# Two-layer block on one Trainium2 core: a new rule for when attention's exponentials may start

### What does this kernel compute?

```python
s = _L0_attn_ref(xn, ...)            # softmax(q.k * scale + slope * distance) . v, then Wo
g = _silu(_L0_ffn_ref(xn, ...))      # top 128 tokens per expert, gelu MLP, weighted mean per token
x = x + s * g
xn = _layernorm(x)
s = _L1_attn_ref(xn, ...)            # a linear recurrence over time
g = _silu(_L1_ffn_ref(xn, ...))      # 2 of 8 experts per token and a shared expert
x = x + s * g
```

### Which lines change?

The limit of two chunks on the maxima's lead is gone. In its place every exponential n gets a number `ahead[n]`: it can't be emitted before that many maxima have been (or all of them). The number is at least the end of the exponential's own chunk plus 12 maxima, and, counted back from the later ones, such that between two exponentials no more than one max has to be made up. All sums and instructions on data stay as they are; only the order of steps in the list changes.

```diff
+MAX_PER_EXP, ROWS_LATER = 1.0, 12
...
+    ahead = [0.0] * (n_exp + 1)
+    for n in reversed(range(n_exp)):
+        ahead[n] = max(ahead[n + 1] - MAX_PER_EXP, min(n_max, first_max[quads[n // G][0] + 1] + ROWS_LATER))
...
-            if k <= quads[min(at["exp"] // G, len(quads) - 1)][0] + 2 and not (n == t.last_max[k] and at["turn_max"] < k - 1):
+            if not (n == t.last_max[k] and at["turn_max"] < k - 1):
                 options.append((t.vector - t.at, "max", n))
-        if at["exp"] < n_exp:
+        if at["exp"] < n_exp and (n >= ahead[at["exp"]] or n == n_max):
             options.append((t.scalar - t.at - EXP_FIRST, "exp", at["exp"]))
```

### Where does the old version spend its time?

The page is one execution under the profiler, slowest core; times in us unless marked ns, Lnnn a source line. Parts: engine busy times, 40 slices in busy tenths (PEclk is TensorE's granted clock), DMA queues, the critical chain, the costliest instruction groups (busy, mean ns, idle before and its releaser), DMA issues.

```text
span 849.8 us, 14596 instructions
## 1 busy us (share of the span) xinstructions
PE 709.6 (83%) x5094; PEld 359.4 (42%) x5094; DVE 606.4 (71%) x1353; ACT 450.6 (53%) x922; POOL 207.0 (24%) x211
## 2 busy tenths in 40 slices
PE   4418878888989979998989989999896889799980
PEld 1117323232232325464544433333333547699870
DVE  7624899899898856577684876878742496888724
ACT  4110333552836757764535437787775265387751
POOL 7900000000000273040404002000000057366770
PEclk9555668695987979998977959899999789599995
DMA  6998320101001011132413003000001401244435
GB/s 155 152 218 161 82 45 1 45 1 44 11 1 54 1 54 29 39 71 57 89 41 74 26 16 73 2 1 2 2 2 54 145 28 50 60 58 66 66 34 153
DMA packets 58946, 48.08 MB, mean 57 GB/s; under 512 B 5753, under 2 KB 52601, under 8 KB 58393
## 3 DMA queue, kind: packets, MB, share of 16 engines
q1 hardware_dynamic: 48122, 37.41, 18.1%
q0 software_dynamic: 10752, 9.73, 7.7%
HBM read 27.92 MB, written 19.00 MB: 55 GB/s over the span
## 4 chain that ended last, share of the span: by engine, by line
PE 53%; DVE 21%; DMA 10%; issue 6%; ACT 4%; POOL 3%; SPq 2%; ACTq 0%; POOLq 0%; DVEq 0%
PE bank L1658 15%; PE bank L1643 12%; DVE part_max L1173 10%; PE bank L1624 6%; DMA acc_d<-arena,add_to 4%; DMA k_d<-arena 3%; PE bank L1585 3%; ACT arena L982 2%; PE bank L1628 2%; PE bank L1647 2%; PE bank L1575 2%; PE bank L1717 2%; PE bank L1706 1%; POOL acc_d L914 1%; PE bank L1757 1%
## 5 line engine op out<-in xcount | busy, mean ns | idle before, releaser
L1173 DVE TENSOR_REDUCE part_max<-bank 128x1 f32<-128x512 f32 (+3 forms) x640 | 352.3, 602 | 82.7 <-PE bank L1624 40.5
L982 ACT ACTIVATE arena<-bank 128x512 f32<-128x512 f32 (+3 forms) x640 | 295.7, 538 | 205.1 <-PE bank L1643 148.9
L1624 PE MATMUL bank<-k_stack,q_stack 60*128 60x512 bf16 (+3 forms) x640 | 201.6, 407 | 49.8 <-DVE part_max L1173 26.9
L1643 PE MATMUL bank<-q_stack,k_stack 60*128 60x512 bf16 (+3 forms) x640 | 174.8, 379 | 11.7 <-ACT arena L982 6.7
L1658 PE MATMUL bank<-arena,v_aug 128*32 128x512 f32 (+3 forms) x1280 | 159.2, 571 | 0.8 <-ACT arena L982 0.8
L1643 PEld LDWEIGHTS bank<-q_stack,k_stack 60*128 60x128 bf16 x640 | 46.5, 95 | 161.1 <-ACT arena L982 139.0
L1624 PEld LDWEIGHTS bank<-k_stack,q_stack 60*128 60x128 bf16 x640 | 53.4, 97 | 119.5 <-DVE part_max L1173 84.6
L1628 PE MATMUL bank<-hide_q,ident_b 64*128 64x128 bf16 x512 | 72.4, 242 | 0.0
L914 POOL DMA_INDIRECT acc_d<-arena,add_to x39 | 61.2, 1569 | 35.4 <-ACT arena L1062 27.3
L894 POOL DMA_INDIRECT sums_d<-arena,token_of x16 | 25.4, 1590 | 152.3 <-DVE arena L1305 148.7
L1628 PEld LDWEIGHTS bank<-hide_q,ident_b 64*128 64x128 bf16 x512 | 47.8, 106 | 19.5 <-issue 7.0
(11 more groups left out here) (269 smaller groups left out, 816.2 us busy)
## 6 DMA issues: line engine op xcount, KB each, us to landing
arena<-in_fc_dram SPq DMA_DIRECT2D x32, 256.0 KB, 2.9
q_stack<-q_d SPq DMA_DIRECT2D x8, 384.0 KB, 7.3
rows_d<-arena SPq DMA_DIRECT2D x3, 890.5 KB, 7.0
lay1b<-rows_d SPq DMA_DIRECT2D x13, 205.5 KB, 2.9
acc_d<-zeros SPq DMA_DIRECT2D x2, 1088.0 KB
q_stack<-in_w_dram SPq DMA_DIRECT2D x1, 2048.0 KB, 9.2
arena<-acc_d SPq DMA_DIRECT2D x8, 256.0 KB, 4.9
q_d<-arena SPq DMA_DIRECT2D x4, 384.0 KB, 7.9
```

The lines of the kernel that those rows point to most:

```text
L982: act.activation(probsT[:, n % NP, lo:QC], bank[2 + n % 3][:, lo:QC], ACT.Exp).then_inc(probsT_ready, 1)
L1173: dve.reduce_max(part_max[:, k % 3, j % 2 * (G // 2) + j // 2, a, kc:kc + 1], bank[MAX_BANKS[n % 3]][:, 0:w], AX.X).then_inc(max_read, 1)
L1624: mm = pe.matmul(bank[MAX_BANKS[n % 3]][:, 0:w], q_stack[rows, c, slot, P * a:P * (a + 1)], k_stack[rows, g, QC * kc:QC * kc + w], start=T ...
L1643: mm = pe.matmul(bank[2 + n % 3][:, lo:QC], k_stack[rows, g, P * kt:P * (kt + 1)], q_stack[rows, c, slot, lo:QC], start=True, stop=True)
```

### What were the times without the change?

| | |
|---|---|
| median of three runs | 851.34 us (850.22 to 852.07) |
| the profiled execution: its time, its span | 851.57 us, 849.8 us |
| PE busy | 709.6 us, 83% |
| DVE busy | 606.4 us, 71% |
| ACT busy | 450.6 us, 53% |
| the span's mean granted PE clock | 0.839 of full |
| chain that ended last | PE 53%, DVE 21%, DMA 10% |

### What was predicted before the run?

DVE and PE with ACT were taken to bound the kernel in turns. Start 84, stage I 153, Stage II 81, stage III 261 and Stage IV 240 sum to 819 us, 3.8% faster; range 798 to 846.

### Faster or slower?

Change in run time: -4.8%.

| | before | changed |
|---|---|---|
| median | 851.71 us (850.22 to 854.97, 4 runs) | 811.64 us (809.74 to 814.16, 4 runs) |
| the profiled execution: its time, its span | 851.57, 849.8 us | 809.74, 808.0 us |
| mean granted PE clock | 0.839 | 0.885 |

The ratio is 0.9523 with an interval of 0.9493 to 0.9554: 4.8% faster. The forecast was 819 us, 3.8% faster. A ratio leaves out a run that was over 1.5% slower than the fastest of its kernel; that happened once, in e11_exp_twice.

A forecast was written before the change was run, and what follows sets the result against it.

The forecast's parts named there:

- stage I: From turn_max 0 to turn_max 4: DVE bounds it, 94% busy, 166.9 us falling to 153 (bounds 149 and 162).
- stage III: From turn_max 7 to the first xn1, the experts: PE bounds it, 276.5 us falling to 261 (bounds 252 and 289).
- the work that moved out: In stage I: two maxima and eight top-k steps fewer take 1.3 and 3.4 us off DVE's work.
- Stage II: From turn_max 4 to turn_max 7: DVE's work 74 us, PE's wait 5, less cover 2; 81.9 us falling to 81.
- thinner cover: Before token_of: steps after the last merge fall from 32 to 26, about 2 us less cover for PE's wait.
- the work pushed in: In stage III: 22 exponentials, 6 pv, a take and a hidden more, 12.5 us of PE work, 245 in all.
- The half-clock loss: In stage III: of 26 us lost at half clock, 7 stay, around f0 and silu0 and the Gelus.
- Stage IV: From the first xn1 on, with time outside the span: four exponentials fewer, minus 2 us, 240.
- The moved DMAs: Row writes at chunks 3, 4, 11, 12: up to 2 us PE idle each, within allowances; queue order priced at nothing.
- Partial gain: Rival: stage I's DVE stays 11% idle, stage III keeps half its clock dips; 836 us, chance 0.23.
- More gain: Rival: every stage reaches its lower bound, 804 us in all; chance 0.12.
- The slower rival: Rival: even alternation drops PE's clock to about 0.7 from stage I on, 48 us more, 866 us; chance 0.15.

The follow-up runs named there:

- e11_exp_twice: The changed kernel with every second exponential's product computed twice into the same bank, everywhere: 833.19 us, ratio 0.9779.
- e9: The changed kernel with DVE also taking a maximum over 128 columns, into a column nothing reads, at every fourth max: 829.32 us, ratio 0.9753.
- e10: The changed kernel with each of the experts' 16 hidden products computed twice into the same bank: 824.81 us, ratio 0.9716.
- e13: The changed kernel run again with no edit, on another chip: 812.65 us, ratio 0.9534.
- e6: The kernel before, with 57 products computed twice in its three long runs of maxima among the experts: 852.49 us, ratio 1.001.
- e1: The kernel before with only the limit of two chunks taken away, exponentials not held back: 843.76 us, ratio 0.9897.
- e4: The changed kernel with at most 1.25 instead of 1.0 maxima to be made up per exponential: 818.85 us, ratio 0.9591.

### Why was the prediction right, and where its terms missed?

**The bounds of the stages.** DVE as the bound of stage I and PE as that of stage III are shown by e9 and e10: 0.93 us per us added on DVE in stage I (0.78 if the stage of the repeat, e13, is the base), 1.0 per us added on PE in stage III. With 0.4 per us added on DVE there, PE is not stage III's only bound.

**Stage I: direction right, two sizes off.** 146.8 us lies below my 153 and below my lower bound of 149. The share of DVE was 142.11 / 146.83 = 97%, not 94%: the upper row that I had for a bound was the answer. The groups of DVE instructions in stage I show why (count | busy, mean ns | idle before, releasers). Before:

```profile
L1173 DVE TENSOR_REDUCE part_max<-bank 128x1 f32<-128x512 f32 (+2 forms) x209 | 119.7, 622 | 17.1 <-PE bank L1624 11.0 <-PE bank L1628 4.4
...
L1263 DVE TENSOR_TENSOR routeT<-routeT 16x256 f32<-16x256 f32 (+1 forms) x8 | 3.1, 391 | 0.0
L1264 DVE TENSOR_TENSOR routeT<-routeT 16x256 f32<-16x256 f32 (+1 forms) x8 | 3.1, 390 | 0.0
```

Changed:

```profile
L1178 DVE TENSOR_REDUCE part_max<-bank 128x1 f32<-128x512 f32 (+2 forms) x209 | 118.3, 621 | 4.0 <-PE bank L1633 1.4 <-PE bank L1629 0.7
...
L1269 DVE TENSOR_TENSOR routeT<-routeT 16x256 f32<-16x256 f32 x1 | 0.4, 407 | 0.0
L1268 DVE TENSOR_TENSOR routeT<-routeT 16x256 f32<-16x256 f32 x1 | 0.4, 402 | 0.0
```

The idle time ahead of the maxima fell from 17.1 to 4.0 us: three banks were cover enough for the pv, as I argued, and more than I allowed. The other size is the work that moved out. I priced a top-k step at one instruction of 0.42 us; of the eight steps that moved seven are merges of two instructions near 0.39 each, so 0.78, and take off 5.4 us, and the eighth has one instruction of 0.40. My eight took off 3.4. The two maxima fewer, on the other hand, are a count from the list, cut at steps of PE: in the trace DVE did 209 in this stage both times. Work: 142.1 instead of 144.3.

**Stage II: the wait right, the work too high.** 77.6 against 81. The wait for token_of is 5.13, where I had 5 and 2 more for thinner cover, which didn't come. DVE's work is 66.98, not 69.6: of the five maxima more that I counted in the list, DVE did one in this stretch (97 against 96). Without the 5.13 its share is 66.98 / 72.44 = 92%, near my 94%.

**Stage III: the sum right, by terms that cancel.** PE's 244.28 at a clock of 0.97 is 237 us of full-clock work, not 245. By this estimate the work pushed in cost some 5 us where I had 12.5 (7, if the work before is taken in the same way, 258.47 x 0.89 = 230). That the larger reading of 0.22 us each counted products that run side by side is a likely reason, not a shown one. The half-clock loss is the 7 that I gave. The idle time is 259.12 - 244.28 = 14.8, not 9. Two of my sums were off as well: the terms of the 12.5 make 12.2, and the lower bound of 252 comes to 250 by its own terms (245 / 0.98). Stretches at the lower clock that remain, the first still at the end of stage II:

```profile
300.00:305.00 5.00, 5.00 (x35) 1.99 (x35) 2.15 (x6) 1.82 (x4) 3.53 (x4) 0.50 0.01 0
427.00:432.00 5.00, 4.77 (x28) 2.40 (x30) 2.96 (x7) 3.59 (x6) 1.80 (x2) 0.66 0.18 52
500.00:510.00 10.00, 8.71 (x62) 4.05 (x62) 7.11 (x17) 7.43 (x13) 0.00 (x0) 0.50 0.01 3
```

Two of them follow directly on the waits for token_of and at f0; the third is short, as is one more from 391 to 394 us. That the removed runs of maxima took their stretches of the earlier trace rows with them is in the trace. Of the 17.4 us, 14.2 are PE's shorter busy time (258.47 to 244.28, for more products: 2139 against 2038) and 3.2 its shorter idle time; that the clock, rather than the changed neighbours of each instruction, made PE's work shorter was not separated (e6). What e1 adds to my account: of the 17.4 us here, about 8 come with the limit's end alone, which I had not priced apart.

**Stage IV.** 242.1, not 240. Four exponentials fewer saved nothing that shows.

**The moved DMAs** at nothing: no wait of ACT over 3 us stands at the first exponentials of chunks 3, 4, 11 and 12, and the waits of ACT that do stand out are the two named. Nor did PE itself wait for experts' data in stage III: the waits that the profile names for it there come to 11.4 us, 6.3 of them for DVE's maxima, and none is for a transfer or for GpSimd. Only behind f0, where DVE waits for the experts' sums, do 3.3 of the 6.3 come from them.

**The rivals.** Partial gain is excluded by DVE's 97%. More gain (804) is as near to 811.6 as the forecast (819) is: its stage I and II came true and went further, its stage III (252) didn't. The slower rival didn't happen in the change: DVE sets the pace with the clock high, as this longer stretch of the changed kernel shows, with PE's weight loads there waiting for DVE 122 times (69.2 us in all, none over 1.5):

```profile
127.50:294.00 166.50, 152.67 (x1243) 54.37 (x1239) 160.29 (x363) 110.81 (x234) 5.69 (x11) 1.00 0.10 27
```

```profile
PEld bank L1629 <- DVE part_max L1178: 69.2, 122, 1.5
```

But e4's profiled run shows the rival's mechanism for 30 us in an order that alternates almost as evenly, so the chance of 0.15 was not idle. The rule of the Trainium skill ("TensorE: Matmul & The Clock Gate", "A second HAM failure mode: psum-queue depth-cycling"), by which such a cycle of banks with short idle gaps falls to the lower clock and rises again many times, has no counterpart in the changed kernel's trace, whose clock is 1.00 over these 166.5 us. The stretch of e4 at 0.51 looks like what it tells of; whether it is the same cause, no run here shows.

### What carries over to other kernels?

Where two engines take turns as the bound, read each stage's busy share of each engine: an even mix of their work was worth most of the idle time of the one that has more of it (in stage I DVE's fell from 17.9 to 4.7 us), and the share it reached was that of its best stretch before. Price a step that moves by all its instructions, and look at which steps move, not at a typical one. After such a change look at the longest waits that remain: here moving two of them later gave another 0.8 to 0.9%, barely clear of the noise, and together with a larger margin it gave nothing.

### What did the runs show of the hardware that was not expected?

In e4 the granted clock was 0.51 from 146 to 176 us though PE was busy for 29.46 of those 30 us, and the six runs of that kernel spread from 816.14 to 828.05 us; the changed kernel, which has one max per exponential there instead of five to four, spread from 809.74 to 814.16. A busy PE by the profile didn't mean a high clock. Why one order falls and the other doesn't stays open.
